# Transposing attention probabilities by VectorE blocks and DMA in place of TensorE

### Which function is being tuned?

```python
x = x + attn(layernorm(x), w_qkv, w_o)
x = x + ffn(layernorm(x), weight, bias, centroids, assignments)

# attn
scores = einsum('bqhgd,bkhd->bhgqk', q, k) * D ** -0.5
bias   = -slope[h] * sqrt(rel), causal            # rel = query - key, -inf above the diagonal
attn   = softmax(scores + bias)
out    = einsum('bhgqk,bkhd->bqhgd', attn, v).reshape(B, S, NH * D) @ w_o

# ffn
dots  = softmax(x @ centroids.T / 0.1);  hits = dots > 0.01
dense = x @ weight.T + bias
out   = where(any(hits, clusters)[:, None] & any(hits, rows)[assignments][None, :], dense, 0)
```

### What does the change do?

The probabilities of a chunk are transposed by VectorE within blocks of 32x32 into a slot of a ring of five (`turn`). SyncE's queue writes the slot to a DRAM tensor and reads it back with its blocks exchanged (`turn_out`, `turn_in`), which completes the transposition. ScalarE makes the high part from the slot, and GpSimd the low part, in place. The rows of a transposed chunk come in another order of keys, so v is copied in that order too. The probability buffer has three tiles instead of six. The loads of weights from the second group on are issued by GpSimd itself, in two transfers a slice of w_qkv instead of three. The last three chunks of the last unit are still transposed by TensorE.

```diff
+            def turn_out(v, c):
+                sp.wait_ge(p_turned, v * CHUNKS + c + 1)
+                sp.dma_start(turned[c], whole_slot(c)).then_inc(p_out[c], 16)
+            def turn_in(v, c):
+                sp.wait_ge(p_out[c], v * 16 + 16)
+                sp.dma_start(whole_slot(c).rearrange("p (i x) -> p i x", i=P // BLK),
+                             turned[c].rearrange("(i r) (j x) -> (r j) i x", i=P // BLK, j=P // BLK)).then_inc(p_in[c], 16)
+            def turn_half(v, b):
+                turn_out(v, 3 * b)
+                turn_in(v, 3 * b)
+                turn_out(v, 3 * b + 1)
+                turn_out(v, 3 * b + 2)
+                turn_in(v, 3 * b + 1)
+                turn_in(v, 3 * b + 2)
...
# GpSimd
+            def load_after(g, n):
+                pool.wait_ge(raw_split, g * (2 * NC) + n + 1)
+                if n + 2 < NC:
+                    load_qkv(g, n + 2)
+                elif n + 2 < 2 * NC:
+                    load_o(g, n + 2 - NC)
+                else:
+                    load_qkv(g + 1, n + 2 - 2 * NC)
...
+            def pT_lo_part(u, c):
+                pool.wait_ge(pT_hi_done, u * CHUNKS + c + 1)
+                pool.tensor_tensor(ring_slot(c), whole_slot(c), pT_hi[:, c % 2, :].bitcast(F32),
+                                   ALU.subtract).then_inc(pT_lo_done, 1)
...
+                plain_body(u + 2)
+                if not last:
+                    plain_body(u + 3)
+                    pool.wait_ge(qkv_mm, (g + 1) * (PROJ_OUTS * QUADS))
+                    split_qkv(g + 1)
...
# VectorE
-            def pT_lo_part(u, c):
-                dve.wait_ge(pT_hi_done, u * CHUNKS + c + 1)
-                dve.tensor_tensor(pT_lo[:, c % 2, :], ps[:, TR[c % 2], :], pT_hi[:, c % 2, :].bitcast(F32),
-                                  ALU.subtract).then_inc(pT_lo_done, 1)
+            def turn(v, c):
+                b, qt, kt, blocks = chunk_blocks(c)
+                dve.wait_ge(probs_ready, v * SCORE_BANKS + 4 * b + 2 * qt + 2)
+                if c == CHUNKS - 1:
+                    dve.wait_ge(pv_mm, v * CHUNKS + CHUNKS + 1)
+                elif c == 0:
+                    dve.wait_ge(pv_mm, v * CHUNKS + CHUNKS)
+                else:
+                    dve.wait_ge(pv_mm, v * CHUNKS + c + 1)
...
+                dve.transpose(whole_slot(c).rearrange("p (j h c) -> p h j c", h=HPG, c=BLK),
+                              source.rearrange("p h (j c) -> p h j c", c=BLK)).then_inc(p_turned, 1)
...
                 if proj:
                     add_bias(u, 2)
                     add_bias(u, 3)
                     normalise(u, 0)
                     normalise(u, 1)
+                    turn(u, 0)
...
                     normalise(u, 2)
                     normalise(u, 3)
+                    turn(u, 1)
+                    turn(u, 2)
...
# TensorE, body of a unit
-                        transpose_probs(u, i)
-                        if i > 0:
+                        if 0 < i < CHUNKS - 1:
                             apply_v(u, i - 1)
...
                     project_out(u, 0)
-                    apply_v(u, CHUNKS - 1)
+                    apply_v(u, CHUNKS - 2)
...
                     scores(u, 0)
                     scores(u, 1)
+                if attn:
+                    apply_v(u, CHUNKS - 1)
```

More of the change, by code:

```diff
@@ L56 @@
 SCORE_BANKS = 8
-PROB_TILES = 6
+PROB_TILES = 3
+RING = 5
+BLK = 32
 QTILES = 4
@@ L102, in build @@
         pT_hi = sb("pT_hi", [P, 2, 512], F32R, att)
-        pT_lo = sb("pT_lo", [P, 2, 512], F32R, att)
+        whole = ExitStack()
+        ring_whole = sb("ring_whole", [P, RING, 512], F32, whole)
+        whole.close()
+        ring = sb("ring", [P, RING, 512], F32R, att)
         oT_hi = sb("oT_hi", [P, 3, 512], F32R, att)
@@ L134, in build @@
         ffn.close()
+        turned = nc.dram_tensor("turned", [CHUNKS, P, 512], F32, kind="Internal").ap()
         ps = ctx.enter_context(nc.psum_tensor("ps", [P, 8, 512], F32))
@@ L199, in build @@
         qk_lo_done = sem("qk_lo_done")
+        p_turned = sem("p_turned")
+        p_out = [sem(f"p_out{c}") for c in range(CHUNKS)]
+        p_in = [sem(f"p_in{c}") for c in range(CHUNKS)]
         pT_lo_done = sem("pT_lo_done")
+        tail_pT_lo = sem("tail_pT_lo")
         oT_lo_done = sem("oT_lo_done")
@@ L307, in score_slices @@
             if qt == 0:
-                return b, qt, [(h, (h % 2) * SEQ, 3 * b, h * P, 8 * b + h) for h in heads]
-            return b, qt, [(h, (h % 2) * SEQ, 3 * b + 1 + pair, (h % 2) * SEQ, 8 * b + HPG + h) for h in heads]
+                return b, qt, [(h, (h % 2) * SEQ, 0, h * P, 8 * b + h) for h in heads]
+            return b, qt, [(h, (h % 2) * SEQ, 1 + pair, (h % 2) * SEQ, 8 * b + HPG + h) for h in heads]
         def chunk_blocks(c):
@@ L314, in chunk_blocks, with ring_slot, pv_view, oT_view @@
             if part == 0:
-                return b, 0, 0, [(3 * b, h * P) for h in range(HPG)]
+                return b, 0, 0, [(0, h * P) for h in range(HPG)]
             kt = part - 1
-            return b, 1, kt, [(3 * b + 1 + h // 2, (h % 2) * SEQ + kt * P) for h in range(HPG)]
+            return b, 1, kt, [(1 + h // 2, (h % 2) * SEQ + kt * P) for h in range(HPG)]
+        def ring_slot(c):
+            return ring[:, c % RING, :]
+        LAST_CHUNK = (0, 2, 3, 5)
+        def pv_view(u, k):
+            bank = ps[:, PV[k % 2], :]
+            if by_tail(u, LAST_CHUNK[k]):
+                return bank
+            return bank.rearrange("p (i h c) -> p h i c", i=P // BLK, h=HPG)
+        def oT_view(u, part, k):
+            tile = part[:, k % 3, :]
+            if by_tail(u, LAST_CHUNK[k]):
+                return tile
+            return tile.rearrange("p (h i c) -> p h i c", i=P // BLK, h=HPG)
+        def whole_slot(c):
+            return ring_whole[:, c % RING, :]
+        def by_tail(u, c):
+            return isinstance(u, int) and u == UNITS and c >= 3
+        def ln_tile(L, j):
+            if j < PROB_TILES:
+                return prob[:, j, :]
+            if isinstance(L, int) and L == 0:
+                return vT[:]
+            if isinstance(L, int) and L >= 6:
+                return bias[:, 2 * (L - 6):2 * (L - 6) + 2, :].rearrange("p h k -> p (h k)")
+            return prob[:, 0, :]
         @block.sync
@@ L331, in load_o @@
                 rows = w_o[bass.ds(g * (HPG * D) + h * D, D), :]
[L332 to L337, removed]
+                sp.dma_start(raw[:, h % 2, 0:HID], rows).then_inc(first_o_loaded[h % 2], 16)
             for t in range(TPQ):
@@ L342, in _ @@
                 load_qkv(0, c)
-            sp.dma_start(prob[0:CLUSTERS, 4, :].bitcast(I32),
+            sp.dma_start(acc[0:CLUSTERS, rows(QUADS - 1, TPQ - 1, 1)].bitcast(I32),
                          assign.rearrange("(a n) -> a n", a=1).broadcast_to([CLUSTERS, HID])).then_inc(assign_loaded, 16)
@@ L354, in _ @@
                 load_o(0, h)
+            sp.wait_ge(onehot_ready, 1)
             load_x(3)
-            with sp.Fori(1, NKV) as g:
-                load_group(g)
+            def turn_out(v, c):
[12 more added lines that the diff above has]
+                turn_in(v, 3 * b + 2)
+            with sp.Fori(0, UNITS - 3) as v:
+                turn_half(v, 0)
+                turn_half(v, 1)
             sp.wait_ge(qkv_mm, PROJ_OUTS * (UNITS - QUADS + 1))
@@ L362, in _ @@
             sp.dma_start(bias_bc[:], b_ffn.rearrange("(a n) -> a n", a=1).broadcast_to([P, HID])).then_inc(bias_loaded, 16)
+            for v in range(UNITS - 3, UNITS - 1):
+                turn_half(v, 0)
+                turn_half(v, 1)
+            turn_half(UNITS - 1, 0)
             for t, n in STORES:
@@ L392, in split, with load_qkv @@
                 pool.tensor_tensor(lo, source, hi.bitcast(F32), ALU.subtract).then_inc(raw_split, 1)
+            def load_qkv(g, c):
+                rows = w_qkv[c * P:(c + 1) * P, :]
+                kv = rows[:, NH * D:].rearrange("p (a n) -> p a n", a=2)[:, :, bass.ds(g * D, D)]
+                pool.dma_start(raw[:, c % 2, 0:HPG * D], rows[:, bass.ds(g * (HPG * D), HPG * D)]).then_inc(raw_loaded[c % 2], 16)
+                pool.dma_start(raw[:, c % 2, HPG * D:QKV_W].rearrange("p (a n) -> p a n", a=2), kv).then_inc(raw_loaded[c % 2], 16)
@@ L395, in split_qkv, with split_o @@
                 for c in range(NC):
-                    pool.wait_ge(raw_loaded[c % 2], g * 128 - 96 + 48 * (c // 2 + 1))
+                    pool.wait_ge(raw_loaded[c % 2], g * 96 - 96 + 32 * (c // 2 + 1))
                     split(raw[:, c % 2, :], wqkv_hi[:, c, :], wqkv_lo[:, c, :], g * (2 * NC) + SETUP + c + 1)
-                pool.wait_ge(raw_split, g * (2 * NC) + NC)
+                    load_after(g, c)
                 pool.sem_inc(wqkv_ready, 1)
[L402 to L407, removed]
+            def split_o(g, h):
+                if isinstance(g, int) and g == 0:
+                    pool.wait_ge(first_o_loaded[h % 2], 16 * (h // 2 + 1))
+                else:
```

(109 more changed lines are left out.)

130 lines of the change are left out of this document (64 added, 66 removed).

### What does the profiler show before the change?

One profiled execution on the slowest core, in us unless ns is written; L12 is line 12 of the kernel. 1 busy time (PEld: TensorE's weight loads), 2 busy tenths in 40 slices (PEclk: granted clock), 3 DMA queues, 4 the chain that ended last, 5 costly groups with the idle time before them and its releaser, 6 DMA issues.

```text
span 1366.6 us, 22702 instructions
## 1 busy us (share of the span) xinstructions
PE 1351.2 (99%) x7050; PEld 1144.3 (84%) x7050; DVE 888.9 (65%) x2800; ACT 588.0 (43%) x1674; POOL 180.0 (13%) x171
## 2 busy tenths in 40 slices
PE   8999999999999999999999999999999999999997
PEld 7788888888888888888888888888888888888886
DVE  7876666566666556666655566666556666676697
ACT  3655343444434434444344444444444444453443
POOL 5000302003200302003010122003020031002102
PEclk9999999999999999999999999999999999999999
DMA  6100101001100101001010011001010010000003
GB/s 194 35 0 0 40 0 39 0 0 38 38 0 0 31 8 38 0 0 38 1 38 0 1 38 38 0 0 38 0 38 0 0 38 29 28 1 0 1 1 123
DMA packets 23591, 31.23 MB, mean 23 GB/s; under 512 B 2320, under 2 KB 10512, under 8 KB 23568
## 3 DMA queue, kind: packets, MB, share of 16 engines
q1 hardware_dynamic: 23568, 30.94, 7.5%
HBM read 26.74 MB, written 4.19 MB: 23 GB/s over the span
## 4 chain that ended last, share of the span: by engine, by line
PE 93%; DVE 4%; POOL 1%; ACT 1%; issue 1%; DMA 0%; SPq 0%; DVEq 0%; POOLq 0%
PE ps L973 80%; PE ps L1017 6%; PE ps L1053 2%; PE ps L1052 2%; PE ps L1137 1%; PE ps L994 1%; POOL selected L450 1%; DVE prob L703 0%; DVE prob L653 0%; PE ps L1066 0%; ACT dist L502 0%; DVE selected L751 0%; DMA acc<-in_L_attn_hidden_states 0%; DVE dist L737 0%; POOL selected L447 0%
## 5 line engine op out<-in xcount | busy, mean ns | idle before, releaser
L973 PE MATMUL ps<-xnT,wqkv_hi 128*128 (+1 forms) x1568 | 490.6, 394 | 0.0
L973 PEld LDWEIGHTS ps<-xnT,wqkv_hi 128*128 128x128 f32 x1568 | 290.3, 188 | 60.3 <-issue 0.4
L973 PE MATMUL ps<-xnT,wqkv_lo 128*128 (+1 forms) x784 | 307.7, 393 | 0.0
L491 ACT ACTIVATE prob<-prob,negmax 128x128 f32<-128x128 f32 (+1 forms) x512 | 228.1, 449 | 181.2 <-DVE negmax L703 180.6
L973 PE MATMUL ps<-wo_hi,oT_hi 128*128 128x512 f32 x512 | 203.3, 397 | 0.0
L973 PE MATMUL ps<-wo_lo,oT_hi 128*128 128x512 f32 x512 | 200.3, 391 | 0.0
L973 PE MATMUL ps<-wo_hi,oT_lo 128*128 128x512 f32 x512 | 199.6, 390 | 0.0
L668 DVE SCALAR_TENSOR_TENSOR qT_lo<-ps,qT_hi 128x512 fp32r<-128x512 f32 x128 | 88.4, 691 | 153.1 <-ACT qT_hi L475 152.7
L674 DVE TENSOR_TENSOR pT_lo<-ps,pT_hi 128x512 fp32r<-128x512 f32 x192 | 131.3, 684 | 76.3 <-ACT pT_hi L480 76.3
L475 ACT ACTIVATE qT_hi<-ps 128x512 fp32r<-128x512 f32 x128 | 76.6, 599 | 232.8 <-PE ps L973 232.8
L973 PEld LDWEIGHTS ps<-xnT,wqkv_lo 128*128 128x128 f32 x784 | 147.4, 188 | 33.3
(11 more groups left out here) (115 smaller groups left out, 1863.3 us busy)
## 6 DMA issues: line engine op xcount, KB each, us to landing
raw<-in_L_attn_w_o SPq DMA_DIRECT2D x32, 256.0 KB, 2.6
raw<-in_L_attn_w_qkv SPq DMA_DIRECT2D x30, 256.0 KB, 2.6
raw<-in_L_attn_w_qkv SPq DMA_DIRECT2D x60, 64.0 KB, 2.4
acc<-in_L_attn_hidden_states SPq DMA_DIRECT2D x3, 1024.0 KB, 7.9
out<-acc SPq DMA_DIRECT2D x3, 1024.0 KB, 4.4
acc<-in_L_attn_hidden_states SPq DMA_DIRECT2D x4, 256.0 KB, 3.8
w_raw<-in_L_ffn_weight SPq DMA_DIRECT2D x1, 1024.0 KB, 5.5
acc<-in_L_attn_w_qkv SPq DMA_DIRECT2D x2, 256.0 KB, 3.2
```

Of the source, the lines that this page charges most:

```text
L491: ins = act.activation(s, s, ACT.Exp, bias=negmax[:, n:n + 1], scale=-1.0, accum_out=rowsum[:, n:n + 1])
L973: ins = pe.matmul(dst, l, r, start=start and m == 0, stop=stop and m == n - 1)
```

### What were the times without the change?

| | |
|---|---|
| time, median of 3 | 1367.9 us (1365.03 to 1367.91) |
| span of the profiled execution | 1366.6 us |
| TensorE busy | 1351.2 us, 99%, 7050 matmuls |
| VectorE busy | 888.9 us, 65% |
| ScalarE busy | 588.0 us, 43% |
| GpSimd busy | 180.0 us, 13% |
| DMA | 31.23 MB, 23 GB/s over the span |
| granted TensorE clock | nine tenths or more in all 40 slices |

### What was predicted before the run?

TensorE, busy for 99% of the span, was taken as the bound. Removing its transposes saves 189 x 0.43 = 81 us, to about 1286 us; seven groups losing 1 us each give 1293 us, taken as 1292 us, range 1281 to 1316 us.

### Faster or slower?

Faster: a run takes 3.0% less time than it did.

The kernel after takes 1325.1 us (median of 4, 1324.4 to 1328.7) against 1367.7 us (median of 4) before: a ratio of 0.970, 95% interval 0.968 to 0.971. It is 42.6 us faster. The prediction said 1292 us, with a range from 1281 to 1316 us, so it had 76 us of gain where 43 came. The profiled execution of the kernel after is the slowest of its four, with a span of 1327.1 us.

The account below looks back on a forecast made before the run.

Parts of the forecast that it names:

- The direction: Whole kernel: faster by over 0.2% with chance 0.93, within 0.2% 0.02, slower 0.05.
- the first term: TensorE's transposes of the probabilities: removing them saves about 0.43 us a chunk in 189 of 192 chunks, 81 us.
- the term for what leaks: Seven groups, with GpSimd splitting the next weights behind its last subtractions and its own loads: 1 us lost each.
- what is added lies on engines with room: VectorE, busy for 65%, swaps a subtraction for a block transpose of similar cost; nearly empty GpSimd gets 247 us.
- The round through DRAM: Each chunk's trip through memory: some 6 us in all, one chunk every 7 us, turned several us ahead of use.
- The strongest way to a slower kernel: Memory round, with VectorE and GpSimd holding each other up: TensorE waits 0.6 us for each of 189 chunks, 1400 us.
- the three block transposes in the second half of a unit: Second half of a unit, where VectorE paces the scores: three block transposes added there might leak gain; no separate size.

### Why was the prediction wrong in size?

**The direction and the first term were right.** The prediction took TensorE as what bounds the kernel, and 0.43 us for the four transposes of a chunk, 81 us in all. With the transposes alone left out of the kernel before, in 174 of 192 chunks, the time fell from 1367.6 to 1292.9 us: 0.43 us a chunk. In the kernel after, a unit without waits takes 36.64 us instead of 39.50 us, 0.48 us a chunk.

**The step that failed is the term for what leaks.** The prediction said that what is added lies on engines with room, since VectorE was busy for 65% and GpSimd "nearly empty". It let TensorE lose 1 us in each of seven weight groups, where GpSimd splits the next group's weights behind its last subtractions, and nothing elsewhere; hence 1292 us and an upper end of 1316 us, where 1325.1 us came. A group loses 4.6 us (27.8 us in six). In the place that the prediction named, the splitting of w_qkv, it is 1.4 us, near its 1 us. The other 3.2 us are lost in the second unit of a group, where GpSimd splits w_o between its subtractions, and that unit had no term. Nor had the start and the end, which lose 12.4 us up to unit 4 and 6.1 us behind unit 28.

**The main cause is the work given to GpSimd, in the groups' order.** With GpSimd's subtractions and its weight loads left out together, the kernel took 1288.6 us instead of 1325.1 us, and every steady unit exactly 36.64 us. These 36.5 us are most of what is missing: thirty units that gain 2.86 us each would give 1367.7 - 85.8 = 1281.9 us, and the kernel after lies 43.2 us above that. With the subtractions alone left out it took 1300.4 us, with the loads alone left out 1306.0 us. In the unit that loses most they act in two ways.

First, GpSimd's subtraction, 1.3 us, holds VectorE's normalisation: 0.35 us on 128x256 alone, up to 1.46 us beside it. GpSimd's copy with one input holds it too (0.70 us). In one such unit four held normalisations add 2.9 us, VectorE starts the low part of q 2.6 us later, and TensorE waits 1.4 us. With the subtractions left out this wait is gone; with only the loads left out it stays. The Trainium skill, "SBUF — State Buffer", section "Who interferes with whom", says that VectorE and GpSimd share one pair of ports, which whoever issues first has for the whole instruction: against VectorE's two-port modes, and against its instructions with two SBUF inputs where GpSimd's reads SBUF. The traces agree: a single-input tensor_scalar (0.35 to 1.46 us), a scalar_tensor_tensor with two SBUF inputs (0.48 us alone, 1.14 us on the mean beside a GpSimd tensor_tensor) and a subtraction from SBUF (0.68 to 1.6 us) are all held, and those that read PSUM, and the block transpose, aren't.

Second, w_o is ready late. This is the order of GpSimd in that unit:

```diff
+                for h, after in enumerate(((1, 2), (3,), (4,), (5,))):
+                    split_o(g, h)
+                    if h < 2 or not last:
+                        load_after(g, NC + h)
+                    if h == HPG - 1:
+                        pool.wait_ge(raw_split, g * (2 * NC) + 2 * NC)
+                        pool.sem_inc(wo_ready, 1)
+                    for c in after:
+                        pT_lo_part(u + 1, c)
```

Up to the signal it does 4 splits, 5 subtractions and 6 load issues, with about 0.66 us between each split and the issue behind it; and the last load stands ahead of the signal, which costs about 1.0 us. TensorE waits 1.4 to 1.9 us for w_o in six of the seven groups (counted at its weight loads). The last group, whose last two splits have no load behind them, has no such wait.

**"Busy for 65%" was no measure of room.** VectorE's order around the projections has next to none. Another form of the normalisation made VectorE 89 us busier, at 73% of the span, and the kernel 98 us slower. With the low parts made by VectorE, from the ring, VectorE was 88 us busier and the kernel took 1371.8 us, the time before the change. So in this order of VectorE's work the change gains only with them on GpSimd, in spite of the hold.

**The round through DRAM cost nothing in the steady part.** It was estimated at 6 us and takes 2.0 + 2.9 us; with GpSimd's subtractions and loads left out TensorE has no idle time in the steady units. The strongest way to a slower kernel, 0.6 us of waiting for every chunk, didn't happen.

**Unit 1 is where the pipeline starts, and it loses 6.2 us** (46.0 us against 42.72 - 2.86 us). Its matmuls wait 3.05 us for the first chunk. Two chains end together there: the first chunk's trip, high part and low part, at 53.24 us, and VectorE's work on the last scores of unit 0, now behind three block transposes, at 53.2 us. With GpSimd's subtractions and loads left out the wait is as long, and VectorE's scores end it (the kernel after, then that run):

```profile
53.45 0.76 PE L1133 MATMUL ps<-pT_hi,v_hi 128*128 128x512 f32 x1 [3.05 <-POOL ring L480]
```

```profile
52.79 1.19 PE L1132 MATMUL ps<-pT_hi,v_hi 128*128 128x512 f32 x2 [3.04 <-DVE negmax L861]
```

So this wait isn't the trip's alone. The prediction had named the three block transposes in the second half of a unit as a place to leak, but its sum had no term for them. The granted clock falls within the wait and is 0.50 from 52.8 to 59.6 us:

```profile
52.81:59.63 6.83, 5.36 (x12) 3.80 (x13) 6.42 (x20) 4.55 (x13) 2.28 (x3) 0.50 0.43 140
59.63:66.46 6.83, 6.73 (x30) 5.21 (x29) 6.40 (x19) 4.34 (x7) 2.20 (x3) 1.00 0.61 188
```

That is its lower level, 1.2 GHz; before the change the clock stays at the higher level there. An estimate from the rows of the unit: TensorE is idle for 4.0 us instead of 1.0 us, and the 5.36 us that it works at half the clock are 2.7 us more than at the full one, together 5.7 of the 6.2 us.

**What stays open.** How the loads cost TensorE the 1.4 us a group around the splitting of w_qkv isn't shown; without them it is gone. The 6.1 us behind unit 28 weren't taken apart. Nor was it tried to put the loads back on SyncE's queue, or the signal for w_o ahead of the last issue.

### What carries over to other kernels?

Before moving work to an idle GpSimd, look for VectorE instructions on SBUF alone that will run beside it, and count the hold (here up to the length of the GpSimd instruction, the block transpose excepted) where VectorE feeds the bounding engine. Take room not from an engine's busy share but from the slack of its order in the tightest stretch, and do it for the unit of the worst duty, not the mean one. Try to put a signal that the bounding engine waits for ahead of work that nobody needs yet (not run here). The DMA through DRAM and back was free in the steady loop here, issued a few microseconds early; in the first turn of the loop there was no earlier work to hide it, nor the block transposes.

### What did the runs show of the hardware?

- The hold between VectorE and GpSimd isn't tied to the fast form of an instruction: a slower form with two SBUF inputs is held too (1.14 us on the mean against 0.48 us alone on 128x256). Nor does it take two inputs on GpSimd's side: a tensor_scalar of 0.35 us took 0.70 us beside GpSimd's copy of 128x512, and 0.73 us in the kernel before. A block transpose of 128x512, from SBUF to SBUF, takes 0.70 us with or without a subtraction of GpSimd beside it.
- A load issued by GpSimd costs its order 0.58 to 0.72 us. Loads of 256 KB landed in 3.1 and 3.2 us where those from SyncE's queue had landed in 2.6 us before the change. In the kernel after, a normalisation beside such an issue kept its 0.35 us.
- A write of 256 KB to DRAM and a read back in pieces of 512 B land in 2.0 us and 2.9 us, 189 times a run, beside 26% to 35% of DMA share in the units.
- Short waits of TensorE can bring its clock down. With the low parts on VectorE, TensorE waits 2.2 to 2.6 us at a stroke twice a group, and behind each of these waits the granted clock is 0.50 for 3.4 us; the mean over the slowest unit is 0.96. In the kernel after, where the waits of that unit are 0.98 and 1.44 us, it stays at 1.00. Not every such wait does it: with the other form of the normalisation one of 2.35 us was followed by a stretch at 0.50, and one of 2.68 us wasn't.
